# Scores of a linear attention from three fp32r products of high and low parts, in place of one fp32 product

## The edit

The rotated keys and queries are split in a high part, rounded to fp32r by ScalarE (`high_keys` once for a unit, `high_queries` once for a step), and a low part, the rest, by VectorE for the keys (`low_keys`) and by GpSimd for the queries (`low_queries`). `score` becomes three fp32r products and waits for both low parts. At the first step of a unit it is put behind the output projection of the step before. The buffers of swapped halves go from 4 to 3.

```diff
-NSWAP = 4
+NSWAP = 3
+KEYS_LOW_AT = 4
...
# VectorE
+            def low_keys(u):
+                f = L1_UNITS[u][1]
+                dve.wait_ge(keys_high, u + 1)
+                nc.vector.tensor_tensor(turned_lo[:, f, :], kT[:, f, :], turned_hi[:, f, :].bitcast(F32), ALU.subtract).then_inc(keys_low, 1)
...
                 if i and slots_of(u)[i - 1][0] in "KQ":
                     rotate_add(u, i - 1)
+                if i == KEYS_LOW_AT:
+                    low_keys(u)
...
# ScalarE
                 if kind == "C":
                     nc.scalar.activation(k_hi[:, f, :], src[:, :], ACT.Copy).then_inc(slot_act, 1)
+                    high_keys(u)
...
+            def high_keys(u):
+                f = L1_UNITS[u][1]
+                act.wait_ge(roped, u * NROPED + 1)
+                nc.scalar.activation(turned_hi[:, f, :], kT[:, f, :], ACT.Copy).then_inc(keys_high, 1)
+
+            def high_queries(s):
+                _, f, i, _ = chunk_of(s)
+                act.wait_ge(roped, (s // CHUNKS + 1) * NROPED)
+                if s >= 2:
+                    act.wait_ge(scores_ready, s - 1)
+                nc.scalar.activation(q_hi[:, s % 2, :, :], qT[:, f, :, i * P:(i + 1) * P], ACT.Copy).then_inc(queries_high, 1)
...
                 take_slot(u, i)
+                if (u, i) == (1, 0):
+                    high_queries(0)
...
                 if s + 1 < NSTEPS:
+                    if (s + 1) % CHUNKS:
+                        high_queries(s + 1)
                     decay_values(s + 1)
+                    if (s + 1) % CHUNKS == 0:
+                        high_queries(s + 1)
                 high_output(s)
...
# GpSimd
+            def low_queries(s):
+                _, f, i, _ = chunk_of(s)
+                pool.wait_ge(queries_high, s + 1)
+                if s >= 2:
+                    pool.wait_ge(scores_ready, s - 1)
+                nc.gpsimd.tensor_tensor(q_lo[:, s % 2, :, :], qT[:, f, :, i * P:(i + 1) * P], q_hi[:, s % 2, :, :].bitcast(F32), ALU.subtract)\
+                  .then_inc(queries_low, 1)
...
             for u, i in IN_FRONT:
+                if (u, i) == (1, 0):
+                    low_queries(0)
                 sines(u, i)
...
                 if s + 1 < NSTEPS:
+                    low_queries(s + 1)
                     decay_queries(s + 1)
                     low_values(s + 1)
...
# TensorE
             def score(s):
                 g, f, i, c = chunk_of(s)
-                pe.wait_ge(roped, (s // CHUNKS + 1) * NROPED)
+                pe.wait_ge(keys_low, s // CHUNKS + 1)
+                pe.wait_ge(queries_low, s + 1)
...
-                nc.tensor.matmul(ps_s[s % 2][:, :], kT[:, f, i * P:(i + 1) * P], qT[:, f, :, i * P:(i + 1) * P],
-                                 start=True, stop=True).then_inc(scores_ready, 1)
+                for j, (k, q) in enumerate(((turned_hi, q_hi), (turned_lo, q_hi), (turned_hi, q_lo))):
+                    last = nc.tensor.matmul(ps_s[s % 2][:, :], k[:, f, i * P:(i + 1) * P], q[:, s % 2, :, :], start=j == 0, stop=j == 2)
+                last.then_inc(scores_ready, 1)
...
-                if s + 1 < NSTEPS:
+                if s + 1 < NSTEPS and c < CHUNKS - 1:
                     score(s + 1)
...
                 if 0 < s < NSTEPS - 1:
                     project_out(s - 1)
+                if s + 1 < NSTEPS and c == CHUNKS - 1:
+                    score(s + 1)
```

More of the change, by code:

```diff
@@ L365, in layer1 @@
         k_lo = sb("k_lo", [P, HALVES, HALF], F32R)
+        turned_hi = sb("turned_hi", [P, HALVES, HALF], F32R)
+        turned_lo = sb("turned_lo", [P, HALVES, HALF], F32R)
+        q_hi = sb("q_hi", [P, 2, GROUP, P], F32R)
+        q_lo = sb("q_lo", [P, 2, GROUP, P], F32R)
         v_rows = sb("v_rows", [P, HALVES, 2, CHUNKS, DH])
@@ L428, in layer1 @@
         roped = sem("roped")
+        keys_high = sem("keys_high")
+        keys_low = sem("keys_low")
+        queries_high = sem("queries_high")
+        queries_low = sem("queries_low")
         scores_ready = sem("scores_ready")
```

## The program it belongs to

```python
q = _rope(q); k = _rope(k)                    # rotated queries and keys
...
scores = jnp.einsum('bhid,bhjd->bhij', qi, ki) * diag[None]
o_intra = jnp.einsum('bhij,bhje->bhie', scores, vi)
o_inter = jnp.einsum('bhid,bhde->bhie', qi * q_dec[None, :, :, None], kv)
kv = blk[None, :, None, None] * kv + jnp.einsum('bhjd,bhje->bhde', ki * k_dec[None, :, :, None], vi)
```

## Baseline

| What | Value |
|---|---|
| Time, median of 3 | 404.39 us |
| Profiled execution, its own time | 401.5 us |
| Its span on the slowest core | 399.6 us (cores 396.4 to 399.6) |
| TensorE busy, whole span | 370.7 us, 93% |
| VectorE, ScalarE, GpSimd busy, whole span | 69%, 55%, 50% |
| 32 to 58 us: TensorE, VectorE, ScalarE, GpSimd busy of 26 us; granted clock | 24.32, 20.66, 19.86, 16.45; 0.93 |
| 84 to 110 us, the same | 25.44, 19.32, 17.96, 16.75; 1.00 |
| 136 to 162 us, the same | 26.00, 19.40, 16.02, 14.50; 1.00 |
| 188 to 214 us, the same | 25.73, 17.42, 15.36, 14.74; 1.00 |

### One profiled run, no edit

One profiled execution on the slowest core, in us unless ns is written; L12 is line 12 of the kernel. 1 busy time (PEld: TensorE's weight loads), 2 busy tenths in 40 slices (PEclk: granted clock), 3 DMA queues, 4 the chain that ended last, 5 costly groups with the idle time before them and its releaser, 6 DMA issues. The chain is left out here.

```text
span 399.6 us, 6447 instructions; the slowest of 8 cores (396.4 to 399.6 us)
## 1 busy us (share of the span) xinstructions
PE 370.7 (93%) x2143; PEld 283.1 (71%) x2143; DVE 274.1 (69%) x651; ACT 219.0 (55%) x482; POOL 199.6 (50%) x202
## 2 busy tenths in 40 slices
PE   6788999999999999999999999999698989999896
PEld 5575877777768878768778677777455767667585
DVE  3696976668768669767757888818846867771931
ACT  1478585466755465754666654432327486781532
POOL 2265655647655456466377675732408456520500
PEclk9699899999999999999999999999989999999999
DMA  6992121000210000000000000460000000000001
GB/s 181 326 296 90 55 66 54 1 2 1 66 54 0 2 0 1 2 2 0 0 2 1 2 1 2 121 169 0 0 2 1 2 1 2 0 2 0 1 2 52
DMA packets 8625, 15.57 MB, mean 39 GB/s; under 512 B 2577, under 2 KB 6162, under 8 KB 8210
## 3 DMA queue, kind: packets, MB, share of 16 engines
q1 hardware_dynamic: 8594, 15.18, 12.7%
HBM read 14.65 MB, written 0.52 MB: 38 GB/s over the span
## 5 line engine op out<-in xcount | busy, mean ns | idle before, releaser
L849 POOL TENSOR_TENSOR swapped<-swapped,sin_sb 128x512 f32<-128x512 f32 x40 | 52.9, 1322 | 44.3 <-ACT swapped L737 44.1
L871 POOL TENSOR_TENSOR v_dec_lo<-v_dec,v_dec_hi 128x512 fp32r<-128x512 f32 x28 | 37.8, 1351 | 38.1 <-ACT v_dec_hi L772 38.1
L918 PE MATMUL proj<-xnT_hi,wkq_hi 128*128 128x512 f32 x74 | 43.5, 588 | 1.7 <-DVE xnT_lo L541 1.4
L861 POOL TENSOR_TENSOR q_dec<-qT,outer_sb 128x512 f32<-128x512 f32 x28 | 39.3, 1405 | 4.0 <-DVE qT L555 4.0
L736 ACT ACTIVATE swapped<-proj 64x512 f32<-64x512 f32 x37 | 22.0, 595 | 29.8 <-PE proj L918 29.7
L1758 POOL TENSOR_TENSOR probs_lo_c<-probs_c,probs_hi_c 128x512 fp32r<-128x512 f32 (+3 forms) x29 | 27.7, 976 | 18.5 <-ACT probs_hi_c L1801 18.3
L595 DVE TENSOR_TENSOR oT_lo<-ps_o,oT_hi 128x512 fp32r<-128x512 f32 x28 | 19.3, 689 | 25.2 <-ACT oT_hi L781 25.2
L781 ACT ACTIVATE oT_hi<-ps_o 128x512 fp32r<-128x512 f32 x28 | 16.6, 595 | 35.8 <-PE ps_o L988 35.8
L761 ACT ACTIVATE v_dec<-v_rows,vdecay_sb 128x128 f32<-128x128 f32 x112 | 35.6, 390 | 0.2
L985 PE MATMUL ps_o<-q_dec,state 128*128 128x128 f32 x224 | 30.8, 282 | 3.7 <-issue 2.9
L988 PE MATMUL ps_o<-scores,v_rows 128*128 128x512 f32 x64 | 33.6, 608 | 0.0
(11 more groups left out here) (308 smaller groups left out, 969.3 us busy)
## 6 DMA issues: line engine op xcount, KB each, us to landing
raw_kq<-in_wkq SPq DMA_DIRECT2D x4, 640.0 KB, 6.1
raw_wo<-in_wo SPq DMA_DIRECT2D x4, 512.0 KB, 4.0
w<-in_w SPq DMA_DIRECT2D x2, 1024.0 KB
x_sb<-in_x SPq DMA_DIRECT2D x4, 256.0 KB, 4.8
decay_sb<-in_decay SPq DMA_DIRECT2D x1, 1024.0 KB, 14.7
outer_sb<-in_outer SPq DMA_DIRECT2D x1, 1024.0 KB, 15.3
rope_c<-in_a_rope SPq DMA_DIRECT2D x1, 1024.0 KB, 7.8
sel_in_c<-in_a_sel SPq DMA_DIRECT2D x1, 768.0 KB, 6.7
```

The lines of the kernel that those rows point to most:

```text
L849: nc.gpsimd.tensor_tensor(swapped[:, r % NSWAP, :], swapped[:, r % NSWAP, :], sin[:, f * HALF:(f + 1) * HALF], ALU.mult)\
L861: nc.gpsimd.tensor_tensor(q_dec[:, s % 2, :, :], qT[:, f, :, i * P:(i + 1) * P], outer[:, g * GROUP:(g + 1) * GROUP, :], ALU.mult).then_in ...
L871: nc.gpsimd.tensor_tensor(v_dec_lo[:, n % 2, :], v_dec[:, n % 2, :], v_dec_hi[:, n % 2, :].bitcast(F32), ALU.subtract)\
L918: last = nc.tensor.matmul(dst, lhs(k, a), rhs(k, b), start=i == 0, stop=i == len(PRODUCTS) - 1)
```

## Expected

TensorE was taken to bound the kernel between 32 and 240 us. Terms: -5.4 (products) + 2.4 (boundaries) + 2 (start) + 0.5 (VectorE additions) = -0.5 us, so 404 us, range 399 to 410.

## Timing with the edit

Slower: a run takes 9.3% more time than it did.

The kernel after takes 439.80 us (median of 4 runs, 439.45 to 445.49) against 404.52 us before (median of 4, with one run of 417.59 beside the three of 402.38 to 404.65): ratio 1.093 (95% interval 1.088 to 1.098). By the two medians it is 35 us slower. The profiled execution took 439.64 us, its span 437.9 us.

The account below looks back on a forecast made before the run.

Parts of the forecast that it names:

- Three fp32r products save 0.17 us a score, 5.4 us in all.: In each score on TensorE: three fp32r products take 0.69 us instead of 0.86, saving 5.4 us over 32 steps.
- GpSimd goes to 80%, below TensorE, so inside a unit the halves are ready before the score.: Inside units: GpSimd rises from some 60 to some 80%, still below TensorE, so the halves never delay a score.
- The boundaries cost 0.8 us at three places and nothing at the four others.: At the seven unit boundaries: 0.8 us added at the three without a covering state product, 2.4 us in all.
- The start costs 2 us.: At the start: GpSimd does two more subtractions before the second step can run, 2 us of their 2.7.
- Slower VectorE additions beside a busier GpSimd, 0.5 us.: On VectorE: additions slow down beside a busier GpSimd, estimated at about 0.5 us.
- The rival, 413 us, with low parts, decayed queries and sines queuing at every boundary.: GpSimd queue at seven boundaries: 1.3 us more at each, 413 us; slower by over 1% had chance 0.28.
- A reading.: At unit boundaries before the change: the score's wait for the last rotated query, read as about 0.76 us each.

## Afterwards

### Why the prediction was wrong

The prediction was 404 us with a range of 399 to 410 and half its chances on no change; the kernel took 439.8. The main cause is twofold. The low part of the queries on GpSimd costs 21 to 23 us: with that operation alone left out the kernel took 416.9 us, which is 14.2 us over the old kernel on that chip, where the whole change is 35.3 us over the old kernel beside it. Moving a unit's first score behind the output projection costs 11 to 12 us: the old kernel with that order and one buffer fewer, and no added operation, took 415.1 us against 402.75, and with all its buffers it lost 11.4 us (median span of the cores at full speed, 410.9 against 399.5). The rest of the change is worth about 2 us net.

- *Three fp32r products save 0.17 us a score, 5.4 us in all.* The mechanism held: 0.69 us in place of 0.86. The Trainium skill, FP8 and Floating Point Precision, TensorE Precision Notes, has true fp32 as four passes through the array; the trace agrees roughly, with 0.86 us against 0.23 for one fp32r product. Part of it is given back. Where the score follows the transposes of a key slot, these hold TensorE for 0.67 us (79.02 to 79.69) ahead of an fp32r product, and 0.43 us (71.60 to 72.03) ahead of the fp32 one: 0.24 us more, seen at four of seven such places; at the others a wait or a lower clock covers it.
- *GpSimd goes to 80%, below TensorE, so inside a unit the halves are ready before the score.* This step failed most. GpSimd's busy time in the attention grew from 128 to 166 us, as large as forecast, but the halves were late. A busy share says nothing about what an operation stands behind. In the last unit GpSimd's queue has, ahead of each low part, the row weights of the next layer, which wait for an output projection of TensorE's: GpSimd idled 3.36 us with the subtraction queued behind, and the scores were drawn into a loop through TensorE, VectorE and GpSimd. The Trainium skill, Perfetto Trace Analysis, Tensor Engine Instruction, calls the queues of ScalarE, VectorE and GpSimd strict FIFOs; the trace agrees, as the ready subtraction ran only behind the late row weights. From the score of chunk 27 to that of chunk 31 the slowest core lost 13.8 us (12.8 by the median of the cores). With the rounding and the low part of chunks 27 to 31 queued one step earlier, the stretch from chunk 28 to the end took 177.3 us instead of 189.9 (177.0 before the change), and the kernel 429.7. But the loop is not the whole of it: 6.6 of the 12.8 us stayed, and the old kernel with the new order alone loses 4.3 us there.
- *The same step, ahead of the last unit.* The last unit is not the whole of the low part's cost: between the scores of chunks 1 and 27 the kernel without it was 9.9 us faster than the one with it. There, too, halves were late inside a unit: GpSimd idled 3.00 us for a rounding that ScalarE made late, behind a value slot of TensorE's, and TensorE idled 1.23 us ahead of the score at 169.84. With a subtraction of constant tables in the low part's place, for which nobody waits, the same stretch was only 1.4 us faster than in the kernel after and the whole kernel took 429.1 us; but that subtraction also slowed VectorE's additions, from 850 ns to 1178, so how the cost divides between GpSimd's being occupied and being waited for stays open.
- *The boundaries cost 0.8 us at three places and nothing at the four others.* Both figures were too small, and the old kernel with the new order alone shows it, with 7.6 us lost between the scores of chunks 1 and 27. The four others were not free: the wait for the state went from 0.7 us to 1.62 at three of them and from nothing to 1.62 at the fourth. The late score makes the mask late, the state update stands behind the mask in VectorE's queue, and the next product idles 1.62 us for the state. With the state update put ahead of the mask that idle time fell to 0.16 us and the kernel with the moved score gained 6.0 us, part of which is the wait that the kernel before had. At the three without a state product, where 2.4 us were forecast, 5.8 were lost (2.2, 1.4 and 2.2); the idle times there are 0.83 us for the mask and 0.45 to 0.62 us for the addition to the residual that frees the projection's bank. I had looked at each engine's arithmetic, and not at what stands behind the mask.
- *The start costs 2 us.* It cost 6.8 us by the second score. The trace puts the rounding of chunk 1's queries on ScalarE at 40.24 us, behind a value slot and two weight roundings, and its low part at 40.93; TensorE idled 2.52 us before the score at 42.30. From the first score to the second it was 3.2 us before and 6.8 after (median of the cores); without the low part it was 5.2, and 3.2 with the new order alone. So about 2 us come with the rounding in ScalarE's queue and 1.6 us with the low part; the prediction had counted the subtractions alone. The first score itself was 2.7 us late. The granted clock was lower here too, 0.80 from 32 to 58 us against 0.93; how much of the loss is the clock's is open.
- *Slower VectorE additions beside a busier GpSimd, 0.5 us.* The term did not appear as forecast, and no row stood behind its size: the rotation additions took 850 ns on average against 1001 before (28 of them in each). They do slow down when GpSimd's extra work runs free of waits: 1178 ns. The Trainium skill, GPSIMD Engine Reference, Specifications, has GpSimd and VectorE share their interfaces to SBUF, with contention when an instruction of VectorE's has two inputs in SBUF; the trace agrees, since the mask, with one operand in PSUM, stayed at 684 ns.
- *The rival, 413 us, with low parts, decayed queries and sines queuing at every boundary.* Its direction was right, its place wrong: at the boundaries without a state product the kernels with and without the low part took the same time within 0.02 us, these boundaries suffered from the new order and VectorE's queue, and the low part did its harm inside the units and in the last one, by about half each.
- *A reading.* The wait for the last rotated query was put at 0.76 us a boundary; that is one row's figure, and 5.0 us over 7 are 0.71. It does not enter the sum.

A further part went to the clock. The granted clock was 0.87 from 240 to 280 us, where it was 1.00 in the same 40 us before, and in the part behind the attention, whose program is the same, it was 0.95 against 0.98 and the time 4.1 us longer. Across the boundary behind chunk 3 the clock cost 1.6 us on six of the eight cores: 15.96 us from the score of chunk 3 to that of chunk 5, and 14.3 us on the two cores whose clock stayed at 1.00. How much of the rest the gaps caused and how much is the core's own can't be told from these runs.

### What to carry to other kernels

Before an operation is added to an engine with time to spare, ask what it stands behind in that engine's queue, and whether anything ahead of it waits for the engine that will wait for it: here such a loop left TensorE idle for 1.4 to 2.7 us a step in the last unit, with GpSimd busy 55% of the time. When a product is moved later, follow its consumer's queue as well: all that stands behind the consumer moves too, here a state update that was needed first. And test the order of a change alone, with the old arithmetic: it told a third of this loss from the rest in one run.

### What the runs showed of the hardware that was not expected

TensorE's clock fell to 0.50 of full speed, 1.2 GHz, after short gaps; that the gaps were the cause is not shown. In the kernel with the low parts of the last chunks queued earlier, the stretch from 192 to 194 us was at 0.50 after 1.62 us of idle time ahead of 190.82. In the kernel after it was the same from 248 to 252 us, after an idle 1.88 us ahead of 246.04:

```profile
244.00:248.00 4.00, 2.12 (x16) 1.99 (x15) 1.54 (x7) 3.75 (x10) 3.20 (x5) 0.91 0.00 0
248.00:252.00 4.00, 2.38 (x8) 1.59 (x8) 2.51 (x12) 1.28 (x5) 1.82 (x2) 0.50 0.00 0
```

There the products of 512 columns start 0.43 us apart (247.97, 248.40, 248.83), at full clock 0.23. The other gaps of 1.62 us in the same kernels, such as the one ahead of 69.83, left the next scores 5.78 us apart, at full clock. Whether the clock falls differs from core to core at one place of one program: on all eight cores of the kernel after TensorE idled 1.62 us at the boundary behind chunk 3 (1.61 on two), and behind it the clock stayed at 1.00 on two cores and fell on six, with 0.77 on average from the score of chunk 4 to that of chunk 5 and 1.65 us more time. The Trainium skill, TensorE: Matmul & The Clock Gate, Part 1: The HAM clock gate, has the two levels, 1.2 GHz for an idle array and 2.4 GHz for a busy one; the trace agrees in both levels, but the lower one came here in a stream of products, behind gaps of 1.62 and 1.88 us.
